# Contractions turned to token rows, row gates, and x1 made in PSUM in a two-part block on one core

**Profile.** How to read it: one execution, slowest core, us unless ns; L and a number is a source line. 1 busy time by engine, 2 the same in 40 slices (tenths; PEclk the granted TensorE clock), 3 DMA queues, 4 the chain that set the end, 5 groups by cost and what they waited for, 6 DMA issues and landing times.

```text
span 673.0 us, 14560 instructions
## 1 busy us (share of the span) xinstructions
PE 660.6 (98%) x5335; PEld 641.3 (95%) x5335; DVE 494.1 (73%) x946; ACT 300.0 (45%) x679; POOL 264.7 (39%) x227
## 2 busy tenths in 40 slices
PE   8989999999999999999999999999999999999998
PEld 6778989999999999999999999999999999999997
DVE  6788887768686777877677686777868677575363
ACT  6755645353443535344353443534444353533222
POOL 5675563333333343333433343233333334233322
PEclk9899999999999999999999999999999999999999
DMA  8533011010101100010111001111010000000000
GB/s 317 171 112 111 17 44 37 32 48 25 39 16 31 47 31 31 16 47 31 31 47 31 31 16 39 39 31 47 18 43 17 16 31 16 17 17 17 17 17 17
DMA packets 15929, 29.52 MB, mean 44 GB/s; under 512 B 1920, under 2 KB 2176, under 8 KB 15904
## 3 DMA queue, kind: packets, MB, share of 16 engines
q1 hardware_dynamic: 15904, 29.19, 13.0%
HBM read 24.92 MB, written 4.26 MB: 43 GB/s over the span
## 4 chain that ended last, share of the span: by engine, by line
PE 85%; DVE 8%; ACT 2%; issue 2%; POOL 1%; DMA 1%; SPq 0%; DVEq 0%; POOLq 0%; ACTq 0%
PE bank L1258 16%; PE bank L1259 16%; PE bank L1260 16%; PE bank L1283 8%; PE bank L1285 8%; PE bank L1284 8%; PE bank L1359 3%; PE bank L1357 3%; PE bank L1358 3%; PE bank L1337 3%; DVE act L856 1%; DVE act L860 1%; PE bank L1390 1%; POOL a_lo L431 1%; DVE den L1002 1%
## 5 line engine op out<-in xcount | busy, mean ns | idle before, releaser
L431 POOL TENSOR_TENSOR a_lo<-act,a_hi 128x512 fp32r<-128x512 f32 x127 | 171.2, 1348 | 339.7 <-ACT a_hi L577 339.7
L577 ACT ACTIVATE a_hi<-act 128x512 fp32r<-128x512 f32 x127 | 80.2, 631 | 181.4 <-DVE act L860 181.4
L1258 PE MATMUL bank<-h2T_hi,w_hi 128*128 128x256 f32 x512 | 145.4, 284 | 0.0
L1258 PE MATMUL bank<-yT_hi,w_hi 128*128 128x256 f32 x512 | 143.3, 280 | 0.1
L1259 PE MATMUL bank<-h2T_lo,w_hi 128*128 128x256 f32 x512 | 142.9, 279 | 0.0
L1260 PE MATMUL bank<-h2T_hi,w_lo 128*128 128x256 f32 x512 | 142.9, 279 | 0.0
L1259 PE MATMUL bank<-yT_lo,w_hi 128*128 128x256 f32 x512 | 142.9, 279 | 0.0
L1260 PE MATMUL bank<-yT_hi,w_lo 128*128 128x256 f32 x512 | 142.9, 279 | 0.0
L856 DVE SCALAR_TENSOR_TENSOR act<-act,bank 128x512 f32<-128x512 f32 x127 | 86.1, 678 | 74.6 <-ACT act L572 73.7
L1283 PE MATMUL bank<-a_hi,w_hi 128*128 128x256 f32 x496 | 139.8, 282 | 0.7 <-POOL a_lo L431 0.7
L1285 PE MATMUL bank<-a_hi,w_lo 128*128 128x256 f32 x496 | 138.5, 279 | 0.0
(11 more groups left out here) (132 smaller groups left out, 1051.7 us busy)
## 6 DMA issues: line engine op xcount, KB each, us to landing
rows<-mod_rows SPq DMA_DIRECT2D x30, 256.0 KB, 3.1
stage<-weights SPq DMA_DIRECT2D x27, 256.0 KB, 4.5
x_sb<-x SPq DMA_DIRECT2D x16, 256.0 KB, 2.9
base<-xT SPq DMA_DIRECT2D x16, 256.0 KB, 2.7
outT<-x1T SPq DMA_DIRECT2D x15, 256.0 KB, 2.0
x1T<-wmod SPq DMA_DIRECT2D x2, 512.0 KB, 3.8
act<-wmod SPq DMA_DIRECT2D x1, 512.0 KB, 6.6
outT<-x1T SPq DMA_DIRECT2D x2, 128.0 KB, 1.7
```

What stands on the lines that cost most here:

```text
L431: pool.tensor_tensor(a_lo[:, s, :], act[:, s % NACT, :], a_hi[:, s, :].bitcast(F32), ALU.subtract).then_inc(alo_ready, 1)
L577: se.activation(a_hi[:, s, :], act[:, s % NACT, :], ACT.Copy).then_inc(ahi_ready, 1)
L1258: pe.matmul(out, w_hi[:, c:c + P], hi, start=k == 0, stop=False)
```

**Timings so far.**

- time, median of 3: 675.01 us
- the profiled execution: its time, its span: 674.86 us, 673.0 us
- granted TensorE clock, mean: 0.997
- TensorE matmul busy in the span: 660.6 us, 98%
- VectorE, ScalarE, GpSimd busy: 494.1, 300.0, 264.7 us
- 0 to 60 us: TensorE, VectorE, ScalarE, GpSimd busy: 54.62, 48.26, 36.80, 39.27 us
- 60 to 100 us: the same: 36.22, 32.56, 20.36, 25.02 us
- TensorE's waits: ww_lo (three), yT_lo, base: 3.3, 1.4, 1.1 us
- a_lo pass of GpSimd, 128x512, mean: 1.348 us

**Reference program.**

```python
mod = (_silu(c) @ wmod).reshape(16, 6, 1, -1)
sa, ca, ga, sb, cb, gb = (mod[:, i] for i in range(6))
ga = (2 * (ga >= 0) - 1) * maximum(abs(ga), 0.25)        # gb alike
h = layernorm(x) * (1 + ca) + sa
# first part, attn(h):
q, k, v = split(rms(h) @ w_qkv.T, 3);  q = rms(q);  k = rms(k);  w = exp(k)
y = sigmoid(q) * (cumsum(w * v) / (cumsum(w) + 1e-06))
u, g = split(y @ w_swiglu.T, 2)
x = x + ga * (h + u * silu(g) @ w_out.T)
h = layernorm(x) * (1 + cb) + sb
x = x + gb * ((silu(h @ w_gate.T) * (h @ w_up.T)) @ w_down.T)
```

**Modification.** The contractions keep activations stationary and move 256 columns of weights, so their results come out with tokens on partitions. The gates are rows, computed by one product for all batches, stored to DRAM and loaded broadcast over partitions (ga_base, ga_x1, gb_out) per batch. GpSimd makes the residual `x + ga * h` in token layout from a second load of x; VectorE multiplies the accumulator by the gate in place in PSUM and adds the residual there; the second LayerNorm reads it there, and ScalarE then copies it to x1 in SBUF. The transposes X and the input xT are gone, and the output is stored in its own layout. In the first batches h has separate places, weight chunk 5 is split by VectorE, v and w*v of batch 0 are one pass, and the order of some steps differs.

```diff
-VECTOR_LO = (0, 1, 2)
+VECTOR_LO = (0, 1, 2, 5)
...
+            def base_part(B):
+
+                b, half, p = B
+                o, h = base[:, p, :, :], h_home(b)
+                x = o
+                pool.wait_ge(gab_loaded, 16 * (b + 1))
+                pool.wait_ge(hT_ps, b + 1)
+                pool.wait_ge(hsq_ready, TPB * (b + 1))
+                if isinstance(b, int) and b == 1:
+                    x = x_sb[:, p, :, :]
+                else:
+                    pool.wait_ge(xb_loaded[p], 16 * (half + 1 - p))
+                pool.tensor_tensor(h, h, on_tiles(ga_base), ALU.mult).then_inc(gh_done, 1)
+                pool.wait_ge(gh_done, b + 1)
+                pool.tensor_tensor(o, h, x, ALU.add).then_inc(base_done, 1)
...
+            def x1_part(B, acc):
+
+                b, half, p = B
+                se.wait_ge(h2_part, TPB * (b + 1))
+                if isinstance(b, int) and b < 2:
+                    se.wait_ge(rows_stored[1], 16)
+                else:
+                    se.wait_ge(out_stored[p], 16 * half)
+                se.activation(x1[:, p, :, :], by_tile(acc), ACT.Copy).then_inc(x1_ready, 1)
...
-            def base_part(B):
-                b = B[0]
-                ve.wait_ge(xT_loaded[B[2]], 16 * (B[1] + 1))
-                ps = hT_home(b)[0]
-                for f in range(KD):
-                    o = base[:, B[2], f, :]
-                    last = ve.scalar_tensor_tensor(out=o, in0=by_feat(ps)[:, f, :], scalar=gate_of(gates, f, b),
-                                                   in1=o, op0=ALU.mult, op1=ALU.add)
-                last.then_inc(base_done, 1)
...
             def x1_part(B, acc):
                 b, half, p = B
                 ve.wait_ge(o_done, b + 1)
-                if isinstance(b, int) and b < 2:
-                    ve.wait_ge(base_done, 2)
-                    ve.wait_ge(rows_stored[1], 16)
-                else:
-                    ve.wait_ge(out_stored[p], 16 * half)
-                for f in range(KD):
-                    ve.scalar_tensor_tensor(out=x1T[:, p, f, :], in0=by_feat(acc)[:, f, :],
-                                            scalar=gate_of(gates_s, f, b), in1=base[:, p, f, :],
-                                            op0=ALU.mult, op1=ALU.add).then_inc(x1_ready, 1)
-
-            def ln2_stats(b):
-                ve.wait_ge(x1_ps, b + 1)
-                for t in range(TPB):
-                    ve.bn_stats(bn2[:, t, :], by_tile(mps[1])[:, t, :]).then_inc(bn2_done, 1)
+                ve.wait_ge(gax_loaded, 16 * (b + 1))
+                ve.scalar_tensor_tensor(out=by_tile(acc), in0=by_tile(acc), scalar=1.0 / 8, in1=on_tiles(ga_x1),
+                                        op0=ALU.mult, op1=ALU.mult).then_inc(go_done, 1)
+                ve.wait_ge(base_done, b + 1)
+                ve.wait_ge(go_done, b + 1)
+                ve.tensor_tensor(by_tile(acc), by_tile(acc), base[:, p, :, :], ALU.add).then_inc(x1_made, 1)
...
+            def ln2_stats(b, acc):
+                ve.wait_ge(x1_made, b + 1)
+                for t in range(TPB):
+                    ve.bn_stats(bn2[:, t, :], by_tile(acc)[:, t, :]).then_inc(bn2_done, 1)
...
-                    ve.scalar_tensor_tensor(out=h2_sb[:, t, :], in0=by_tile(mps[1])[:, t, :], scalar=mv2[:, t, 0:1],
+                    ve.scalar_tensor_tensor(out=h2_sb[:, t, :], in0=by_tile(acc)[:, t, :], scalar=mv2[:, t, 0:1],
...
             def out_part(B):
                 b, _, p = B
                 ve.wait_ge(d_done, b + 1)
-                for f in range(KD):
-                    o = x1T[:, p, f, :]
-                    ve.scalar_tensor_tensor(out=o, in0=by_feat(acc_d)[:, f, :], scalar=gate_of(gates_s, KD + f, b),
-                                            in1=o, op0=ALU.mult, op1=ALU.add).then_inc(out_ready, 1)
+                ve.wait_ge(gb_loaded, 16 * (b + 1))
+                ve.scalar_tensor_tensor(out=by_tile(acc_d), in0=by_tile(acc_d), scalar=0.5, in1=on_tiles(gb_out),
+                                        op0=ALU.mult, op1=ALU.mult).then_inc(gd_done, 1)
+                ve.wait_ge(gd_done, b + 1)
+                ve.wait_ge(x1_ready, b + 1)
+                o = x1[:, p, :, :]
+                ve.tensor_tensor(o, by_tile(acc_d), o, ALU.add).then_inc(out_ready, 1)
...
+            def gate_sign():
+
                 ve.wait_ge(gate_step, 1)
-                ve.tensor_scalar(gate_sgn[:, :, :], gate_raw[:, :, :], 0.0, 2.0, ALU.is_ge,
-                                 ALU.mult).then_inc(gate_step, 1)
-                ve.scalar_tensor_tensor(out=gate_abs[:, :, :], in0=gate_raw[:, :, :], scalar=-1.0,
-                                        in1=gate_raw[:, :, :], op0=ALU.mult, op1=ALU.max).then_inc(gate_step, 1)
+                ve.tensor_scalar(gate_sgn, gate_raw, 0.0, 0.5, ALU.is_ge, ALU.subtract).then_inc(gate_step, 1)
+
+            def gate_abs():
+                ve.wait_ge(gate_step, 2)
+                ve.scalar_tensor_tensor(out=gate_raw, in0=gate_raw, scalar=-1.0, in1=gate_raw,
+                                        op0=ALU.mult, op1=ALU.max).then_inc(gate_step, 1)
+
+            def gate_rows():
                 ve.wait_ge(gate_step, 3)
-                ve.tensor_scalar(gate_abs[:, :, :], gate_abs[:, :, :], 0.25, None, ALU.max).then_inc(gate_step, 1)
-                ve.wait_ge(gate_step, 4)
-                ve.scalar_tensor_tensor(out=gates[:, :, :], in0=gate_sgn[:, :, :], scalar=-1.0,
-                                        in1=gate_abs[:, :, :], op0=ALU.add, op1=ALU.mult).then_inc(gate_step, 1)
-                ve.wait_ge(gate_step, 5)
-                ve.tensor_scalar(gates_s[:, 0:KD, :], gates[:, 0:KD, :], 1.0 / 8, None,
-                                 ALU.mult).then_inc(gates_ready, 1)
-                ve.tensor_scalar(gates_s[:, KD:, :], gates[:, KD:, :], 0.5, None, ALU.mult).then_inc(gates_ready, 1)
-                ve.wait_ge(gates_ready, 2)
+                ve.wait_ge(rows_stored[0], 16)
+                ve.scalar_tensor_tensor(out=rows_sb[2], in0=gate_raw, scalar=0.5, in1=gate_sgn,
+                                        op0=ALU.max, op1=ALU.mult).then_inc(gate_step, 1)
...
-            for f, acc in enumerate((acc_d, acc_o)):
-                ve.wait_ge(d_half, f + 1)
-                o = x1T[:, b % 2, f, :]
-                ve.scalar_tensor_tensor(out=o, in0=acc[:, half(0)], scalar=gate_of(gates_s, KD + f, b), in1=o,
-                                        op0=ALU.mult, op1=ALU.add).then_inc(out_half, 1)
+            ve.wait_ge(gb_loaded, 16 * NBATCH)
+            ve.wait_ge(x1_ready, NBATCH)
+            for t, acc in enumerate((acc_d, acc_o)):
+                ve.wait_ge(d_half, t + 1)
+                o = x1[:, b % 2, t, :]
+                ve.scalar_tensor_tensor(out=acc[:, half(0)], in0=acc[:, half(0)], scalar=0.5, in1=gb_out[:, :],
+                                        op0=ALU.mult, op1=ALU.mult).then_inc(gd_half, 1)
+                ve.wait_ge(gd_half, t + 1)
+                ve.tensor_tensor(o, acc[:, half(0)], o, ALU.add).then_inc(out_half, 1)
...
-                for f in range(KD):
-                    out = acc[:, f * SEQ:(f + 1) * SEQ]
+                for t in range(TPB):
+                    out = acc[:, t * D:(t + 1) * D]
                     for k in range(2):
-                        c = out_col(w0, 2 * s + k, f)
-                        hi, lo = a_hi[:, s, k * SEQ:(k + 1) * SEQ], a_lo[:, s, k * SEQ:(k + 1) * SEQ]
-                        first = s == 0 and k == 0 and f == 0
+                        c, a = out_col(w0, 2 * s + k), k * SEQ + t * P
+                        hi, lo = a_hi[:, s, a:a + P], a_lo[:, s, a:a + P]
+                        first = s == 0 and k == 0 and t == 0
                         end = s == STEPS - 1 and k == 1
-                        pe.matmul(out, w_hi[:, c:c + P], hi, start=first, stop=False, skip_group_check=True)
-                        pe.matmul(out, w_hi[:, c:c + P], lo, start=False, stop=False, skip_group_check=True)
-                        last = pe.matmul(out, w_lo[:, c:c + P], hi, start=False, stop=end, skip_group_check=True)
+                        pe.matmul(out, hi, w_hi[:, c:c + D], start=first, stop=False, skip_group_check=True)
+                        pe.matmul(out, hi, w_lo[:, c:c + D], start=False, stop=False, skip_group_check=True)
+                        last = pe.matmul(out, lo, w_hi[:, c:c + D], start=False, stop=end, skip_group_check=True)
...
-            def X(B, attn=True):
-                b, _, p = B
-                pe.wait_ge(x1_ready, KD * (b + 1))
-                if attn:
-                    pe.wait_ge(yThi_ready, b + 2)
-                    pe.wait_ge(yTlo_ready, b + 2)
-                for t in range(TPB):
-                    for f in range(KD):
-                        last = pe.transpose(by_tile(mps[1])[:, t, f * P:(f + 1) * P],
-                                            x1T[:, p, f, t * P:(t + 1) * P], ident[:, :])
-                last.then_inc(x1_ps, 1)
...
```

(167 more changed lines are left out.)

165 lines of the change are left out of this document (81 added, 84 removed).

**Outcome.** Run time went up by 0.65%.

The changed kernel takes 679.54 us (median of six runs, 678.95 to 681.15) beside 675.63 us for the kernel before in its six. The medians differ by 3.91 us, 0.58%; the recorded ratio is 1.0065, with a 95% interval of 1.0051 to 1.0078: slower, by less than 1%, and outside the forecast range of 664.5 to 671.5.

What follows compares the result with a forecast made beforehand. TensorE was taken to bound the kernel in steady state; 675.0 - 7.0 (transposes) + 0.5 (end), with the start at zero, gave 668.5, stated as 668.0 us, range 664.5 to 671.5.

Steps and rivals of the forecast that it cites:

- Bound: Steady-state loop: TensorE busy 41.30 of 41.3 us, so only what leaves TensorE's own queue shortens the loop.
- The transposes: TensorE, each batch: four transposes of x1 leave, saving 0.44 us a batch, 7.0 us over 16 batches.
- The turned matmuls: Contractions on TensorE: still twelve a step of 256 moving columns, starts 0.12 us apart, so no gain or loss.
- The start: First batches: one 1.1 us wait for the old residual goes, a new wait may come; net put at zero.
- the wait for the copy: Contraction of batch 1 may wait up to 1 us for ScalarE's copy, behind other work.
- its strongest way to a slower kernel: Start: three GpSimd residuals of 2.7 us, all 8.1 us reaching TensorE with port contention, give 677 us; slower 0.03.
- The end: After the last matmul: one more VectorE pass over 256 columns, with its semaphore 0.5 us added.

**Why the prediction was wrong.**

- **Bound.** It said that TensorE bounds the loop and that other engines' new work is free there. Right: TensorE is busy for 41.30 of 41.30 us in the same stretch after, though VectorE's work rose to 32.98 us and GpSimd's to 17.08.
- **The transposes.** It counted 0.44 us a batch, 7.0 in all, for the four transposes of x1. Right in size, as far as the runs tell: between the kernel with only its contractions turned and the changed one a loop batch falls by 0.45 us, from 40.31 to 39.86, and the transposes are the work that leaves TensorE there.
- **The turned matmuls: a missed term.** It counted "no gain or loss", from start times rounded to 0.01 us, 0.12 us apart for two projection matmuls; the rows that it names hold none of a contraction. With the contractions turned alone the kernel took 678.33 us against 675.83, and a loop batch 0.24 us more: 3.8 us over 16 batches, more than half of the expected gain. The starts in the trace, to the nanosecond and averaged over the loop (distances above 140 ns left out), are 116.6 ns apart in the contractions before and 118.4 when turned; the projections, in the turned form already, stood at 119.1 (120 distances) in the kernel before. The expansions, which were not touched, went from 116.7 to 117.2 ns. 96 times 1.8 ns and 192 times 0.5 ns are 0.27 us a batch, an estimate that fits the 0.24 measured. The rows of two digits hid 2 ns, and that is not small beside a gain of 7 us in all.
- **The start: the step that failed, and the main cause.** It put the net of the start "at zero". By the cumulative sum of batch 3 the changed kernel is 6.85 us late, although two groups of transposes, 0.9 us, are gone by then. With the wait for ScalarE's copy, GpSimd's residual passes for three batches, the two loads held behind the copy and VectorE's gate rows taken away one after another, the time went from 679.54 to 677.03 (the first two together), 674.61 and 672.29 us. So 7.3 us, the whole slowdown of 3.9 us and more, hang on new waits and new work of other engines in the first 80 us, not on slower matmuls. What is left then is 3.7 us faster than the kernel before, with necessary work left out, where 6.5 to 7.0 were forecast; a loop batch is 0.21 us shorter, 3.4 us over 16, so the transposes' gain less the turned matmuls' cost.
- **What it had of that.** It named the wait for the copy and priced it at up to 1 us. It cost 2.1 us of idle TensorE, and yet the time fell by no more than 0.5 us without it, which is within the spread: the next cumulative sum started only 0.33 us sooner, as another chain ended just behind. It named GpSimd's passes as its strongest way to a slower kernel, at 677 us, and gave the whole of that side 3 chances in 100. These passes are the larger part of what the trace shows in the changed kernel: GpSimd has no idle time above 0.1 us from 58.07 to 78.36 us, with four of them, 5.1 us, ahead of batch 2's scale. Left out for three batches, they gave 1.4 us alone. It missed the DMA queue: loads issued in order, with the gate row of batch 2 and x of batch 3 standing behind a wait for ScalarE's copy (issued at 65.0 and 65.5 us, where x of batch 3 had been issued at 15.06), and VectorE's and GpSimd's queues each with a consumer of these loads ahead of batch 2's scales. Moved ahead of that wait they gave 2.4 us, but this was measured without the residual passes; with them VectorE stood 1.28 us for x and GpSimd 0.1 us for the gate row. And it missed the gate rows, a replacement for six small passes: left out last, they gave 2.3 us.
- **The end.** It added 0.5 us for one more VectorE pass behind the last matmul. Measured: the last contraction's last group starts 4.56 us later than before and VectorE ends 5.16 us later, so 0.6 us.
- **The clock.** Nothing was said of it. The profiled execution after had 3.4 us at half clock (1.2 GHz), from 63.7 us on behind the 2.1 us idle time, and again from 97.9 us behind the 2.6 us idle time that ended at 97.3; the one before had one such stretch, from 21.5 us on, behind a stage of small matmuls. One stretch more is about 1.7 us, and it is no accident of one execution: the six runs of the changed kernel all have a mean granted clock of 0.994 or 0.995, which is about 3.5 us lost beside full clock, while nineteen of the kernel before have 0.997 (thirteen) or 1.0 (six), about 1.4 us. So some 2 us of the slowdown, an estimate from these clocks, came by way of the clock. With all four causes gone the runs lose 1.5 us to it. An idle stretch isn't always followed by such a drop: without the first three causes TensorE idled 2.6 us up to 91.5 us and stayed at full clock.

How the 7.3 us divide among the single causes is less sure than their sum: they mask each other, and only their order of removal was measured. All but the first were measured in kernels that leave out work the result needs. Moving the loads alone in the full changed kernel wasn't tried, and it could give little: there both loads wait for GpSimd's residual of batch 1, made at 63.21 us, as long as for the copy, and only the 1.8 to 2.3 us from there to their issue are the queue's order.

**What to carry to other kernels.**

In a kernel whose loop is full, ask of every change to the prologue which queue it enters and what stands behind it there: two passes put into GpSimd's full queue delay the scales behind them, and a DMA queue that waits for a late copy delays loads of quite other batches. Removing one visible wait of the full engine says little, since a second chain may end just behind it; follow the chain of waits back to a DMA issue, and look at each engine's own queue beside it: the load that the chain names can land just as the engine comes free. And take the distance of repeated matmuls from many starts, not from two: here 2 ns each were worth 3.8 us by the loop.

**What the runs showed of the hardware.**

Turning a stream of matmuls isn't free, though their size and number stay: 116.6 ns from start to start with weights stationary and activations moving, 118.4 with activations stationary and weights moving, both 256 columns at 2.4 GHz, one weight load each. The untouched expansions slowed too, from 116.7 to 117.2 ns, so the operand that stands still isn't the whole account. Why was not found. The Trainium skill, in "TensorE: Matmul & The Clock Gate", section "Wait — 56ns, not 53.3ns?", states columns ÷ 2.4 GHz plus about 2.5 ns for back-to-back matmuls, an estimate of 109.2 ns for 256 columns; both measured rates lie above it, and the measurement decides.

VectorE's passes with both inputs in SBUF can slow down beside GpSimd; those with an input in PSUM didn't in this trace. The timeline of VectorE in the changed kernel, while GpSimd splits weights from 31.30 to 36.0 us and works on from there:

```profile
33.52 0.67 DVE L943 SCALAR_TENSOR_TENSOR act<-act,bank 128x512 f32<-128x512 f32 x1
34.29 0.69 DVE L947 TENSOR_TENSOR act<-act,bank 128x512 f32<-128x512 f32 x1
34.90 1.65 DVE L1064 TENSOR_TENSOR ww_lo<-tok,ww_hi 128x512 fp32r<-128x512 f32 x1
36.47 1.77 DVE L1201 SCALAR_TENSOR_TENSOR rows_a<-h_sb,den 16x512 f32<-16x512 f32 x1
```

The third line takes 0.69 us at 81.0 us, when GpSimd idles, so it costs 1 us more here; the fourth, on 16 partitions only, is no cheaper than one on 128. GpSimd's own passes take 1.57 to 1.74 us there and 1.29 alone. Which of the two pays goes in this trace mostly by which started first: in the loop VectorE's pass over two SBUF inputs just ahead of a GpSimd pass keeps its 0.69 us and GpSimd's takes 1.7, while a pass of 128x256 that starts just behind one of GpSimd's takes 1.5 us instead of 0.48. Not every slow one had two such inputs: one over 128x2 with a single input took 1.24 us at 66.76 us and 0.16 at 27.48. The Trainium skill, "GPSIMD Engine Reference", section "1. Specifications", says that its SBUF interfaces are shared with VectorE, with contention for VectorE's instructions with two SBUF inputs, among others; the trace agrees, with 0.69 against 1.65 us. So GpSimd's residual passes can cost twice at a busy start: in its own queue, and in VectorE's. How much of their cost was the second wasn't measured.
